# Turning token tiles, attention sums and P with the DMA crossbar in place of TensorE, in a fused attention and quantised feed-forward kernel

## The diff under test

Three kinds of turning leave TensorE and are made by transposing DMAs, all issued by SyncE in one order list: token tiles 16 to 31 (xd), the sums of own tiles 4 to 14 (pd), and P of own tiles 8 to 15 (td). For these own tiles there is no diagonal matrix: VectorE multiplies a chunk of P by its weight in place (ap), then the DMA turns it into a ring of eight buffers that take the place of the two load buffers of the tokens. ScalarE's copies of turned data out of PSUM go away for the same items. The order lists of all engines are new; of each only a few lines stand here.

```diff
+
+TILES_TURNED = 16
+SUMS_TURNED = (4, 5, 6, 7, 8, 9, 10, 11, 12, 13, 14)
+PROB_TURNED = 8
+
...
-x7.3 w6.0 xt23 f6.1 pt7 w6.1 q24 xt24 q25 q26 q27 q28 q29 q30 q31 f7.0 s8.0 s8.1 w7.0 s8.2 s8.3 f7.1
-s8.4 s9.0 s9.1 w7.1 t8.0 f8.0 t8.1 s9.2 x8.0 t8.2 s9.3 x8.1 t8.3 s9.4 x8.2 t8.4 x8.3 x8.4 s10.0 t9.0
...
+q30 q31 f7.0 s8.0 s8.1 w7.0 s8.2 s8.3 f7.1 s8.4 s9.0 s9.1 w7.1 f8.0 s9.2 x8.0 s9.3 x8.1 s9.4 x8.2
+x8.3 x8.4 s10.0 s10.1 x9.0 s10.2 s10.3 x9.1 s10.4 x9.2 x9.3 s10.5 x9.4 w8.0 f8.1 w8.1 s11.0 s11.1
...
+s12.2 s12.3 f11.1 s12.4 s12.5 w11.1 s12.6 s13.0 s13.1 f12.0 f12.1 s13.2 x12.0 s13.3 x12.1 s13.4
+x12.2 x12.3 s13.5 x12.4 s13.6 x12.5 x12.6 s14.0 s14.1 s14.2 x13.0 s14.3 x13.1 s14.4 x13.2 x13.3
...
+w7.0 mx8.2 mx8.3 mx8.4 al8 ap8.0 lt8 ap8.1 mx9.0 ap8.2 mx9.1 ap8.3 w7.1 ap8.4 mx9.2 mx9.3 mx9.4 al9
...
+SYNC_ORDER = """
+ld0 ld1 ld2 ld3 ld4 ld5 ld6 ld7 ld8 ld9 ld10 ld11 ld12 ld13 ld14 ld15 ld16 ld17 pd4 pd5 ld18 xd16
+ld19 xd17 ld20 xd18 ld21 xd19 xd20 ld22 xd21 ld23 ld24 xd22 ld25 xd23 pd6 ld26 ld27 ld28 ld29 pd7
+ld30 ld31 td8.0 td8.1 td8.2 xd24 td8.3 xd25 td8.4 xd26 xd27 xd28 xd29 xd30 td9.0 xd31 td9.1 pd8
+td9.2 td9.3 td9.4 td10.0 td10.1 td10.2 td10.3 pd9 td10.4 td10.5 td11.0 td11.1 td11.2 td11.3 td11.4
+td11.5 pd10 pd11 td12.0 td12.1 td12.2 td12.3 td12.4 td12.5 td12.6 td13.0 td13.1 pd12 td13.2 td13.3
+td13.4 td13.5 td13.6 td14.0 td14.1 td14.2 td14.3 pd13 td14.4 td14.5 td14.6 td14.7 td15.0 td15.1
+td15.2 td15.3 td15.4 td15.5 td15.6 td15.7 pd14
+"""
...
+def sums_to(f, by_dma):
+
+    return sum((k in SUMS_TURNED) == by_dma for k in range(f + 1))
+
+
+def ring_use(n):
+
+    return (n - CH0[min(PROB_TURNED, NQ)]) // 8 + 1
+
...
+    turned_p = xs_own.bitcast(BF16)
+    ptd = [turned_p[:, i * 512:(i + 1) * 512] for i in range(8)]
...
         pool = n in POOL_TILES
         engine.wait_ge(g_xn if pool else v_xn, tiles_to(n, pool))
 
+
+    def sums_turned(engine, f):
+
+        if f in SUMS_TURNED:
+            engine.wait_ge(d_pt, 16 * sums_to(f, True))
+        else:
+            engine.wait_ge(v_pt, sums_to(f, False))
+
+    def prob_turned(engine, n):
+
+        if n >= CH0[PROB_TURNED]:
+            engine.wait_ge(d_tp[n % 8], 16 * ring_use(n))
+        else:
+            engine.wait_ge(t_p, n + 1)
 
     def tensor_program(t):
         turn_free = prob_free = None
         out_free = [None, None]
+        turned_seen = set()
+
+        def turned(tiles):
+            ns = [LN_POS[L] for L in tiles]
+            if min(ns) < TILES_TURNED:
+                t.wait_ge(a_xt, 1 + max(n for n in ns if n < TILES_TURNED))
+            for n in ns:
+                if n >= TILES_TURNED and n not in turned_seen:
+                    t.wait_ge(d_xt[n - TILES_TURNED], 16)
+                    turned_seen.add(n)
...
             elif kind == "q":
                 g, h, cc = q_place(i)
                 if cc == 0:
-                    t.wait_ge(a_xt, 8 * g + 4 if g else 2 * h + 2)
+                    turned(LN_ORDER[8 * g:8 * g + 4] if g else LN_ORDER[2 * h:2 * h + 2])
...
                 t.wait_ge(a_q, q_done(p))
-                t.wait_ge(a_xt, 1 + max(LN_POS[L] for L in range(min(4 * b + 4, 2 * p + 2))))
+                turned(range(4 * b, min(4 * b + 4, 2 * p + 2)))
...
             elif kind == "x":
                 p, b = i, j
                 n, nk = idx(p, b), width(p, b) // 128
-                t.wait_ge(a_pt, n + 1)
+                if p < PROB_TURNED:
+                    t.wait_ge(a_pt, n + 1)
+                    prob = ptb[n % 2]
+                else:
+                    prob_turned(t, n)
+                    prob = ptd[n % 8]
                 if b == 0 and p >= 1:
                     t.wait_ge(a_px, p)
                 last = b == n_chunks(p) - 1
                 for k in range(nk):
                     L = 4 * b + k
                     for h in range(2):
-                        mm = t.matmul(ps_px[h][:, :], ptb[n % 2][:, k * 128:(k + 1) * 128],
+                        mm = t.matmul(ps_px[h][:, :], prob[:, k * 128:(k + 1) * 128],
                                       xn[:, L * C + h * 512:L * C + (h + 1) * 512],
                                       start=(L == 0), stop=(last and k == nk - 1))
                 mm.then_inc(t_c, 1)
...
             elif kind == "w":
-                t.wait_ge(v_pt, i + 1)
+                sums_turned(t, i)
...
             elif kind == "xt":
                 s.wait_ge(t_x, i + 1)
-                if i == 16:
-                    s.wait_ge(g_xn, len(POOL_TILES))
-                if i == 24:
-                    s.wait_ge(t_w[1], 8)
                 s.copy(out=tile_T(LN_ORDER[i]),
                        in_=ps_turn[i].rearrange("p (a t) -> p a t", a=NCH)).then_inc(a_xt, 1)
...
                 if n >= 8:
-                    s.wait_ge(t_p, n - 7)
+                    prob_turned(s, n - 8)
...
             elif kind == "px":
                 s.wait_ge(t_c, CH0[i + 1])
                 s.wait_ge(v_rl, i + 1)
-                if i >= 1:
-                    s.wait_ge(t_pt, i)
+                if i - 1 in SUMS_TURNED:
+                    sums_turned(s, i - 1)
+                elif i >= 1:
+                    s.wait_ge(t_pt, sums_to(i - 1, False))
...
+            elif kind == "ap":
+                n, w = idx(i, j), width(i, j)
+                v.wait_ge(a_al, i + 1)
+                v.wait_ge(a_e, n + 1)
+                v.tensor_scalar(out=pr[n % 8][:, 0:w], in0=pr[n % 8][:, 0:w],
+                                scalar1=alpha[i % 2][:, j:j + 1], scalar2=None,
+                                op0=ALU.mult).then_inc(v_ap, 1)
             elif kind == "lt":
...
     def sync_program(y):
         y.dma_start(out=identb[:, :], in_=d["identb"][:, :]).then_inc(d_id, 16)
         y.wait_ge(d_wq[1][1], 16)
-        for n in range(NT):
-            L, s = LN_ORDER[n], X_SLOT[n]
-            if X_USE[n]:
-                normalised(y, max(k for k in range(n) if X_SLOT[k] == s))
-            y.dma_start(out=xs[s], in_=d["xall"][L * 128:(L + 1) * 128, :]).then_inc(d_x[s], 16)
-            if n == 11:
-                y.wait_ge(t_m, 16)
-                for i in range(4):
-                    y.dma_start(out=xn32[:, (8 + 2 * i) * C:(10 + 2 * i) * C],
-                                in_=d["wker"][:, 2 * i * C:(2 * i + 2) * C]).then_inc(d_ker[i], 16)
-            if n == 15:
-                y.dma_start(out=biasb[:, :], in_=d["biasb"][:, :]).then_inc(d_bias, 16)
+        for kind, i, j in steps(SYNC_ORDER):
+            if kind == "ld":
+                n, L, s = i, LN_ORDER[i], X_SLOT[i]
+                if X_USE[n]:
+                    normalised(y, max(k for k in range(n) if X_SLOT[k] == s))
+                y.dma_start(out=xs[s], in_=d["xall"][L * 128:(L + 1) * 128, :]).then_inc(d_x[s], 16)
+                if n == 11:
+                    y.wait_ge(t_m, 16)
+                    for k in range(4):
+                        y.dma_start(out=xn32[:, (8 + 2 * k) * C:(10 + 2 * k) * C],
+                                    in_=d["wker"][:, 2 * k * C:(2 * k + 2) * C]).then_inc(d_ker[k], 16)
+                if n == 15:
+                    y.dma_start(out=biasb[:, :], in_=d["biasb"][:, :]).then_inc(d_bias, 16)
+            elif kind == "xd":
+                L = LN_ORDER[i]
+                normalised(y, i)
+                if i == 16:
+                    y.wait_ge(g_xn, len(POOL_TILES))
+                if i == 24:
+                    y.wait_ge(t_w[1], 8)
+                y.dma_start_transpose(out=tile_T(L), in_=xn[:, L * C:(L + 1) * C]).then_inc(
+                    d_xt[i - TILES_TURNED], 16)
+            elif kind == "pd":
+                y.wait_ge(a_px, i + 1)
+                if i == 4:
+                    y.wait_ge(t_s, CH0[4])
+                if i >= 9:
+                    y.wait_ge(t_w[1], i)
+                y.dma_start_transpose(out=chunks(pxt(i)), in_=pxn[:, :]).then_inc(d_pt, 16)
+            elif kind == "td":
+                n, w = idx(i, j), width(i, j)
+                y.wait_ge(v_ap, n + 1 - CH0[PROB_TURNED])
+                if n == CH0[PROB_TURNED]:
+                    normalised(y, NT - 1)
+                if n - 8 >= CH0[PROB_TURNED]:
+                    y.wait_ge(t_c, n - 7)
+                y.dma_start_transpose(
+                    out=ptd[n % 8][:, 0:w].rearrange("p (a t) -> p a t", a=w // 128),
+                    in_=pr[n % 8][:, 0:w]).then_inc(d_tp[n % 8], 16)
...
```

## What the kernel has to compute

```python
xn = _layernorm(x, axis=-1)
# attention
q = jnp.einsum('btc,dc->btd', xn, Wq)
k = jnp.einsum('btc,dc->btd', xn, Wk)
v = jnp.einsum('btc,dc->btd', xn, Wv)
qk = jnp.einsum('bqd,bkd->bqk', q, k) * scale
qk = jnp.where(causal, qk, -jnp.inf)
attn_out = jnp.einsum('bqk,bkd->bqd', jax.nn.softmax(qk, axis=-1), v)
# feed-forward
w = simulate_quantize_int4(kernel)
y = jnp.einsum('bsd,df->bsf', xn, w) + bias
lora = jnp.einsum('bsr,rf->bsf', jnp.einsum('bsd,dr->bsr', xn, a), b)
return x + attn_out + y + lora
```

## The kernel as it stood

| What | Value |
|---|---|
| Time, median of 3 runs (lowest, highest) | 512.04 us (511.66, 512.23) |
| Profiled execution, its own time | 513.96 us |
| Its span on the slowest core, core 7 | 512.4 us |
| Spans of the eight cores | 503.6 to 512.4 us |
| Granted TensorE clock, mean of core 7 | 0.989 |
| TensorE busy (core 7) | 484.4 us, 95% |
| VectorE, ScalarE, GpSimd busy | 209.4, 183.3, 111.4 us |

### One profiled run, no edit

The page is one execution under the profiler, slowest core; times in us unless marked ns, Lnnn a source line. Parts: engine busy times, 40 slices in busy tenths (PEclk is TensorE's granted clock), DMA queues, the critical chain, the costliest instruction groups (busy, mean ns, idle before and its releaser), DMA issues.

```text
span 512.4 us, 8532 instructions; the slowest of 8 cores (503.6 to 512.4 us)
## 1 busy us (share of the span) xinstructions
PE 484.4 (95%) x2771; PEld 244.6 (48%) x2771; DVE 209.4 (41%) x430; ACT 183.3 (36%) x385; POOL 111.4 (22%) x104
## 2 busy tenths in 40 slices
PE   5698989999989899988999999999999999999996
PEld 1244865554544354443444554545444455444452
DVE  4036867588875547452323131301134131412201
ACT  4014666654441141312344443333333353334020
POOL 6301210309982343220020020022001000200220
PEclk9999999999999899998999999999999999999999
DMA  8997499910004567641020011022002000110211
GB/s 80 155 193 242 130 308 300 214 78 3 1 1 142 176 196 233 233 131 43 1 82 1 1 43 41 1 83 82 1 0 84 1 1 1 43 41 2 81 43 42
DMA packets 15114, 45.27 MB, mean 88 GB/s; under 512 B 1600, under 2 KB 5824, under 8 KB 14304
## 3 DMA queue, kind: packets, MB, share of 16 engines
q0 software_dynamic: 9312, 22.68, 17.9%
q1 hardware_dynamic: 5760, 22.06, 13.5%
HBM read 42.76 MB, written 8.39 MB: 100 GB/s over the span
## 4 chain that ended last, share of the span: by engine, by line
PE 74%; DMA 12%; DVE 5%; issue 4%; POOL 2%; ACT 1%; DVEq 0%; SPq 0%; ACTq 0%; POOLq 0%
PE bank L398 22%; PE bank L430 21%; PE bank L454 7%; PE bank L385 7%; PE bank L462 7%; DMA xs<-xall 5%; PE bank L304 5%; DMA xn<-wk 3%; PE bank L415 3%; DMA xn<-wker 2%; DVE bst L556 2%; DVE xn L581 2%; PE bank L357 1%; PE bank L438 1%; DMA xr<-xown 1%
## 5 line engine op out<-in xcount | busy, mean ns | idle before, releaser
L430 PE MATMUL bank<-xn,ptb 128*128 128x512 bf16 x544 | 127.1, 379 | 0.0
L398 PE MATMUL bank<-xnT,qT 128*128 128x512 bf16 (+1 forms) x528 | 117.9, 369 | 0.8 <-ACT qT L507 0.4
L591 DVE TENSOR_REDUCE negm<-bank 128x1 f32<-128x512 f32 (+1 forms) x72 | 47.3, 660 | 136.2 <-PE bank L398 114.3
L430 PEld LDWEIGHTS bank<-xn,ptb 128*128 128x128 bf16 x544 | 51.6, 98 | 54.3
L398 PEld LDWEIGHTS bank<-xnT,qT 128*128 128x128 bf16 x528 | 50.3, 98 | 52.5 <-issue 1.3
L530 ACT CAST ptb<-bank 128x512 bf16<-128x512 f32 (+1 forms) x72 | 40.5, 563 | 96.6 <-PE bank L415 96.4
L517 ACT ACTIVATE pr<-bank,negm 128x512 bf16<-128x512 f32 (+1 forms) x72 | 47.9, 665 | 68.3 <-DVE negm L591 68.0
L385 PE MATMUL bank<-xnT,m_sb 128*128 128x512 bf16 (+1 forms) x320 | 60.2, 343 | 6.3 <-ACT xnT L499 2.2
L454 PE MATMUL bank<-weff,xnT 128*128 128x512 bf16 x256 | 62.1, 386 | 3.2 <-DVE xr L634 3.0
L761 POOL DMA_DIRECT2D out<-xr x15 | 8.3, 554 | 258.1 <-DVE xr L634 255.0
L385 PEld LDWEIGHTS bank<-xnT,m_sb 128*128 128x128 bf16 x320 | 30.8, 99 | 30.8 <-issue 10.1
(11 more groups left out here) (69 smaller groups left out, 374.0 us busy)
## 6 DMA issues: line engine op xcount, KB each, us to landing
xs<-xall SPq DMA_DIRECT2D x22, 512.0 KB, 5.6
xr<-xown POOLq DMA_DIRECT2D x16, 512.0 KB, 3.8
out<-xr POOLq DMA_DIRECT2D x15, 512.0 KB, 3.4
xnT<-xall SPq DMA_DIRECT2D x10, 512.0 KB, 8.9
xn<-wker SPq DMA_DIRECT2D x4, 1024.0 KB, 14.1
xn<-wq POOLq DMA_DIRECT2D x8, 256.0 KB, 10.8
xn<-wk POOLq DMA_DIRECT2D x8, 256.0 KB, 12.0
wv_sb<-wvT POOLq DMA_DIRECT2D x2, 1024.0 KB, 16.9
```

Source lines behind the costliest of these rows:

```text
L398: mm = t.matmul(ps_s[n % 2][:, 0:w], q_of(p)[:, cc * 512 + (p % 4) * 128:cc * 512 + (p % 4 + 1) * 128], tokens_T[:, b, cc, 0:w], start=(cc ...
L430: mm = t.matmul(ps_px[h][:, :], ptb[n % 2][:, k * 128:(k + 1) * 128], xn[:, L * C + h * 512:L * C + (h + 1) * 512], start=(L == 0), stop=( ...
L591: v.reduce_max(negm[p % 2][:, b:b + 1], ps_s[n % 2][:, 0:w], axis=AX.X, negate=True).then_inc(v_mx, 1)
```

## Measured

The kernel now needs 3.2% less time.

The change is faster: 497.08 us (median of 4 runs, 496.09 to 498.07), against 512.13 us for the kernel before in the same comparison; the ratio is 0.968 with a 95% interval of 0.9639 to 0.9721. That is 15 us of the 17 that were forecast. In three executions, here and in the experiments (546.34, 563.02 and 581.43 us), the cores of one die ran at a lower granted clock; they are left out of every median and ratio.

A forecast was written before the change was run, and what follows sets the result against it. TensorE was taken as the bound in the second half. P 11.0, token tiles 7.0 and sums 4.8 us make 22.8; less 3.5 for idle time and 2 for new waits, about 17 us gained: 495 us, range 488 to 527.

The forecast's parts named there:

- the 17 that were forecast: Whole kernel: the predicted gain, 22.8 us of turning less 3.5 us and 2 us, about 17 us.
- The price of a turn: TensorE's queue: four blocks of P hold it 0.22 us, a token tile's or sum's eight transposes 0.44 us.
- The latency: P's path through VectorE and DMA: some 3 us of 8.6 us in the order, leaving 5 to 6 us.
- The way to the other side: After 240 us, 67 turns in one queue at 4.5 us each: 301 us instead of 272, ending near 541; slower 0.28.
- the early stage: 160 to 240 us, TensorE busy 72.20 of 80 us: about half the tokens' share, 3.5 us, not gained.
- new waits: Allowance for waits the change might add, no place given: 2 us taken off the gain.

## Review

### Why the prediction was right

**The main cause.** The kernel went from 512.1 to 497.1 us because TensorE lost 17 us of turning after the first scores of own tile 8, where it hardly waits for anything (0.3 us on the slowest core): that part fell from 269.9 to 252.2 us on all eight cores. With P alone given back to TensorE it was 265.6 us again, and TensorE was busy for 11.2 us more in it.

**The price of a turn was right.** The prediction priced turns by the distance between the starts of neighbours in TensorE's queue (0.22 us for four blocks of P, 0.44 us for eight transposes), not by the 219 ns that one matmul lasts (the page of the kernel before):

```profile
L415 PE MATMUL bank<-diag,pr 128*128 128x128 bf16 x272 | 26.9, 219 | 2.2 <-ACT ptb L530 2.2
```

For that part of the run this makes 11.0 us for P, 3.1 us for token tiles 25 to 31 and 3.1 us for seven sums, 17.2 us together; measured 17.7. By mean durations P alone would have been 200 x 0.219 = 44 us, which no run comes near.

**The latency was covered, but by less than it seems.** Five to six us were counted as left between the multiplication of P and its use. A turned piece of P landed in 2.5 us (median) from its issue, and no core waits for one after the change. But SyncE issues the pieces one after another: from the end of a piece's multiplication to its landing it took 2.5 to 11.3 us on core 4 (median 5.1). The later pieces of an own tile are used later, so each landed before its first product, by 0.7 us at the least. With the token tiles of the early part turned by TensorE again, most cores waited up to 1.4 us for one piece.

**The way to the other side did not happen.** It took a turn to hold the queue for 4.5 us; SyncE issues a piece of P in 1.19 us, and 52 of them with 15 larger turns fit into 252 us. Even their times from issue to landing, one behind the other, make 52 x 2.5 + 8 x 3.7 + 7 x 4.2 = 189 us.

**The term that was mis-sized is the early stage.** The prediction let go 3.5 us for token turns that leave the stage with idle time, and 2 us for new waits; the four sums of that stage it counted as gained. In fact the part up to own tile 8 gave nothing of its 5.7 us (thirteen sets of eight transposes at 0.44 us) and lost 1.9 us more, 7.6 us in place of the 5.5 that were let go. That is the difference between the 495 us forecast and the 497.1 measured. With that part put back as before (but for one token tile), and the rest of the change kept, the ratio to the kernel before was 0.966, against 0.970 for the change on the same chip (the intervals overlap), and the part took 237.2 us against 239.2. The step that failed is that new waits were looked for in P's path, where there were none; they came among the token loads. There the new DMA work met transfers that were already on the path: VectorE's wait for tokens rose from 17.3 to 32.4 us (medians of the cores), the output sums stood behind it in VectorE's list, and TensorE's wait for them rose from 4.7 to 9.2 us.

**What it was in that stage, and what stays open.** Turning by DMA stretches the time between the normalisations of tiles 16 and 24 from 46.5 to 54.3 us in the old order of steps. The new order is not to blame: with the old one and the turns on the DMA the ratio was 0.977 against 0.970 (the intervals touch), and the early part took 244.4 us against 239.2. The traces split the stretch. Two load buffers take turns, so it holds four rounds, and each round has three parts: until SyncE issues the next load, until it lands, and until VectorE normalises it. Means over tiles 18 to 25 of all cores are 0.1, 5.1 and 5.7 us before and 1.2, 6.5 and 5.8 us after. Of the 10.3 us that four rounds lost, some 4.4 are therefore later issue (between two loads SyncE now issues a turn, 1.32 us in the median) and 5.4 slower landing. With the loads issued ahead of the turns the parts are 0.1, 5.9 and 6.8 us: the late issue is gone, the landing is still slow (5.5 us on the same chip with these token tiles turned by TensorE), the wait went over in part to the residual rows (median 5.7 to 12.3 us), and the ratio stayed at 0.969. So late issue and slower landing both stand in the way, and removing the first alone gained nothing. That loads land later because the turns share the 16 DMA engines with them is likely but not shown: no run measured the engines one by one.

### What to carry to other kernels

Price work that leaves a full engine by the distance between starts in its queue, and count it only in stretches where that engine does not wait: here such a sum came to 17.2 us where 17.7 were measured. Ask of a DMA that replaces engine work what else is moving at that time. Here the turns were free in the part where the DMA engines had been busy for 5% of the time (240 to 300 us), and not among the token loads, where they had been busy for 52%; turning the token tiles there on TensorE again cost nothing (ratio 0.966 with the whole early part undone, 0.961 with token tiles 16 to 23 alone, against 0.968 to 0.970). In a stage where engines in fixed order wait for loads, look for the next wait before taking one away: in two kernels here another took its place.

### What the runs showed of the hardware

A turning DMA moves data at about half the rate of a plain one here. The hardware queue carried 22.06 MB in 13.5% of 512.4 us before, and 35.70 MB in 29.8% of 495.5 us after; the added 13.64 MB took 147.7 - 69.2 = 78.5 us of all 16 engines, 174 GB/s, where the plain transfers ran at 22.06 MB / 69.2 us = 319 GB/s. Contention with the token loads explains little of it: from 243 us on, where there are none, the added 10.5 MB took 57.4 us, 183 GB/s. The Trainium skill (page "Advanced Engine Details and Errata", section "X-Bar Transpose (TRN2)") says that "TRN2 transpose DMAs are as fast as regular DMAs"; this trace does not agree.

After two of its waits in the early stage the granted clock of TensorE fell, so these waits cost more than their length. Stretches of core 4 after the change (the third figure from the right is the granted clock; the last line is a finer cut), and the matmuls behind the two waits:

```profile
180.00:190.00 10.00, 8.27 (x30) 3.28 (x31) 3.94 (x7) 0.42 (x2) 4.16 (x4) 0.83 0.94 229
190.00:200.00 10.00, 9.68 (x47) 4.22 (x46) 4.93 (x10) 2.07 (x5) 3.23 (x3) 1.00 0.57 194
...
210.00:220.00 10.00, 9.87 (x42) 4.38 (x43) 5.02 (x9) 2.65 (x6) 3.47 (x3) 0.70 0.52 192
...
210.00:214.00 4.00, 3.87 (x13) 1.67 (x14) 2.13 (x3) 0.70 (x2) 0.77 (x2) 0.50 0.67 234
```

```profile
180.57 2.29 PE L509 MATMUL bank<-weff,xnT 128*128 128x512 bf16 x8 [2.98 <-DVE xr L694]
182.66 3.21 PE L517 MATMUL bank<-wv_sb,xnT 128*128 128x512 bf16 x8
...
210.13 3.57 PE L509 MATMUL bank<-weff,xnT 128*128 128x512 bf16 x8 [5.69 <-DVE xr L694]
213.50 0.63 PE L465 MATMUL bank<-diag,pr 128*128 128x128 bf16 x4
213.93 2.94 PE L485 MATMUL bank<-xn,ptb 128*128 128x512 bf16 x8
```

After waits of 2.98 and 5.69 us, groups of eight matmuls that take 1.89 us at the full 2.4 GHz took up to 3.21 and 3.57 us; from 210 to 214 us the granted clock was 0.50, which is 1.2 GHz, its lower level. The two waits cost a further 0.4 + 1.3 and 1.7 + 0.2 + 1.1 us, about 4.7 us in all.
